# Linear attention with its projection copies on two engines, attention projections as row halves, a new order of turns, and six unused matmuls

### Which function is being tuned?

```python
h = tokenize(x, ...)                             # cross-attention of each 4x4 patch: 64 channels, 256 tokens an image
h = h + linear_attention(layernorm(h), ...)      # q, k centred and squared, kv = k2^T v, out = (v + q2 kv) W_out + b
h = h + ffn(layernorm(h), ...)

def ffn(x):                                      # the transformer block
    h = rmsnorm(x, ln1_w)
    q, k, v = h @ wq.T, h @ wk.T, h @ wv.T       # 4 query heads, 2 key heads, 16 wide
    q, k = rope(q), rope(k)                      # q * cos + rotate_half(q) * sin
    att = softmax(causal(q @ k.T / 4))
    x = x + (att @ v) @ wo.T
    flat = rmsnorm(x, ln2_w)
    weights = top2(softmax(flat @ router_w.T))   # 8 experts
    return x + sum(weights[e] * ((silu(flat @ w1[e].T) * (flat @ w3[e].T)) @ w2[e].T) for e in experts)
```

### What does the change do?

Stage b: the copies of the projections out of PSUM, scaled by the reciprocal deviation and with the bias added, are halved by image. VectorE keeps the first image's; ScalarE scales the second's and GpSimd adds the bias. The last sum into h2 goes from VectorE to GpSimd. The transpose of a group on TensorE is issued one step earlier. Stage c: the padded weight image is gone; a projection is two matmuls of 64 rows into two banks. The weights are scaled on ScalarE, later. VT has a third buffer. The turns of b and c alternate more finely. Two full-array matmuls go ahead of scores 1, 2 and 3 of the first group, into a bank that the next matmul starts anew.

```diff
@@ -879,11 +879,27 @@
+        def add_bias(t):
+            for j in range(2):
+                pool.wait_ge(S["second_scaled"], 4 * t + (2 * j + 2))
+                second = QKV[t % 3][:, 2 * j:2 * j + 2, :, 64:128]
+                b = bias[:].rearrange("p (b c) -> p b c", b=4).unsqueeze(1).broadcast_to([128, 2, 4, 64])
+                nc.gpsimd.tensor_tensor(second, second, b, ALU.add).then_inc(S["second_ready"], 1)
+
+        def add_values(t, u):
+            pool.wait_ge(S["o1_ready"], t + 1)
+            pool.wait_ge(S["voh_ready"], t + 1)
+            nc.gpsimd.tensor_tensor(h2[t][:], O1[:], VOH[u % 2][:], ALU.add).then_inc(S["h2_ready"], 1)
+
         def step(t, u):
...
             yield
+            if has(t):
+                add_bias(t)
             yield
+            if has(t - 2):
+                add_values(t - 2, u)
@@ -902,7 +918,8 @@
         def squares(t, u):
-            act.wait_ge(S["qkv_ready"], 8 * t + 8)
+            act.wait_ge(S["qkv_ready"], 4 * t + 4)
+            act.wait_ge(S["second_ready"], 2 * t + 2)
             wait(act, "scaled_ready", 2 * t)
@@ -917,6 +934,18 @@
                                      ACT.Copy).then_inc(S["kvd_ready"], 1)
+
+        def scale_second(t):
+            act.wait_ge(S["rstd_ready"], t + 1)
+            wait(act, "voh_ready", t - 2)
+            wait(act, "kv_mm", t - 2)
+            for j in range(2):
+                act.wait_ge(S["qkv_mm"], 2 * t + (j + 1))
+                for h in range(2):
+                    q = 2 * j + h
+                    nc.scalar.activation(QKV[t % 3][:, q, :, 64:128],
+                                         projected(t, j, 1)[:, 256 * h:256 * h + 256].rearrange("p (b c) -> p b c", b=4),
+                                         ACT.Copy, scale=RSTD[:, 2 * q + 1:2 * q + 2]).then_inc(S["second_scaled"], 1)
@@ -1022,7 +1054,7 @@
         def step(t, u):
-            if has(t):
+            if t == 0:
                 transpose_in(t, u)
@@ -1034,6 +1066,9 @@
                 fold_output(t - 2)
+            if has(t + 1):
+                transpose_in(t + 1, u + 1)
+            if has(t - 2):
                 outputs(t - 2)
@@ -1093,13 +1129,12 @@
                 for h in range(2):
-                    for i in range(2):
-                        q = 2 * j + h
-                        nc.vector.scalar_tensor_tensor(
-                            QKV[t % 3][:, q, :, 64 * i:64 * i + 64],
-                            projected(t, j, i)[:, 256 * h:256 * h + 256].rearrange("p (b c) -> p b c", b=4),
-                            RSTD[:, 2 * q + i:2 * q + i + 1], bias[:].rearrange("p (b c) -> p b c", b=4),
-                            ALU.mult, ALU.add).then_inc(S["qkv_ready"], 1)
+                    q = 2 * j + h
+                    nc.vector.scalar_tensor_tensor(
+                        QKV[t % 3][:, q, :, 0:64],
+                        projected(t, j, 0)[:, 256 * h:256 * h + 256].rearrange("p (b c) -> p b c", b=4),
+                        RSTD[:, 2 * q:2 * q + 1], bias[:].rearrange("p (b c) -> p b c", b=4),
+                        ALU.mult, ALU.add).then_inc(S["qkv_ready"], 1)
@@ -1115,14 +1150,11 @@
-        def finish(t, u):
+        def finish(t):
             dve.wait_ge(S["out_mm"], t + 1)
...
             nc.vector.tensor_tensor(tiles(O1[:]), tiles(pOUT[:]), each(RQ[:]), ALU.mult).then_inc(S["o1_ready"], 1)
-            dve.wait_ge(S["o1_ready"], t + 1)
-            dve.wait_ge(S["voh_ready"], t + 1)
-            nc.vector.tensor_tensor(h2[t][:], O1[:], VOH[u % 2][:], ALU.add).then_inc(S["h2_ready"], 1)
@@ -1242,7 +1274,7 @@
         nc.gpsimd.memset(eps_rms[:], RMS_EPS).then_inc(S["prep_pool"], 1)
-        for k in range(2):
+        for k in range(3):
             nc.gpsimd.memset(VT[k][:], 0.0).then_inc(S["prep_pool"], 1)
@@ -1315,11 +1347,15 @@
     def scalar(act):
-        act.wait_ge(S["consts_loaded"], 64)
-        nc.scalar.activation(ident_b[:], c("ident", 128), ACT.Copy).then_inc(S["prep_act"], 1)
-        for k, half in enumerate(mask_raw):
-            nc.scalar.activation(mask_b[:, k], half[:], ACT.Copy).then_inc(S["prep_act"], 1)
-        act.wait_ge(S["prep_pool"], 4)
+        def prepare():
+            act.wait_ge(S["consts_loaded"], 64)
+            for a, b in ((384, 448), (0, 128), (128, 256), (256, 384)):
+                nc.scalar.activation(w_in[:, a:b], wsb[:, C_W["w_in"] + a:C_W["w_in"] + b], ACT.Copy,
+                                     scale=w("ln1_w", 1)).then_inc(S["prep_act"], 1)
+            nc.scalar.activation(ident_b[:], c("ident", 128), ACT.Copy).then_inc(S["prep_act"], 1)
+            for k, half in enumerate(mask_raw):
+                nc.scalar.activation(mask_b[:, k], half[:], ACT.Copy).then_inc(S["prep_act"], 1)
+            act.wait_ge(S["prep_pool"], 5)
@@ -1364,8 +1400,8 @@
             act.wait_ge(S["v_mm"], t + 1)
-            wait(act, "pv_mm", 3 * (t - 1))
-            nc.scalar.activation(VT[u % 2][:, :, :, 0:16], pA[:, 0:256].rearrange("p (q g f) -> p q g f", q=4, g=4),
+            wait(act, "pv_mm", 3 * (t - 2))
+            nc.scalar.activation(VT[t % 3][:, :, :, 0:16], pA[:, 0:256].rearrange("p (q g f) -> p q g f", q=4, g=4),
                                  ACT.Copy).then_inc(S["vt_ready"], 1)
@@ -1418,20 +1456,23 @@
         pe.wait_ge(S["consts_loaded"], 64)
-        pe.wait_ge(S["prep_act"], 3)
-        pe.wait_ge(S["prep_dve"], 7)
...
             if t == 0 and n == 0:
+                pe.wait_ge(S["prep_act"], 7)
                 pe.wait_ge(before["ht_ready"], GROUPS)
                 pe.wait_ge(before["hsq_ready"], GROUPS)
-                pe.wait_ge(before["qkv_ready"], 8 * GROUPS)
+                pe.wait_ge(before["qkv_ready"], 4 * GROUPS)
+                pe.wait_ge(before["second_scaled"], 4 * GROUPS)
             if n == 0:
...
             wait(pe, "exp_ready", 12 * t + (n - 2))
+            if t == 0 and 0 < n < 4:
+                for _ in range(2):
+                    nc.tensor.matmul(pS[n % 3][:], ident_b[:], mask_b[:, 0, :], start=True, stop=True)
             nc.tensor.matmul(pS[n % 3][:], ident_b[:], mask_b[:, min(part, 1), :], start=True, stop=False)
@@ -1497,28 +1538,30 @@
             if t == 0:
-                pe.wait_ge(before["qkv_ready"], 8 * GROUPS)
+                pe.wait_ge(before["qkv_ready"], 4 * GROUPS)
+                pe.wait_ge(before["second_scaled"], 4 * GROUPS)
             wait(pe, "ks_ready", 2 * t)
...
         def use_v(t):
+            if t == 0:
+                pe.wait_ge(S["prep_act"], 4)
             pe.wait_ge(S["urt_ready"], t + 1)
-            wait(pe, "kc_ready", 2 * t)
+            wait(pe, "ks_ready", 2 * t)
             wait(pe, "rl_ready", t - 2)
...
-        def project(dst, i, which, done):
-
-            nc.tensor.matmul(dst[:], w_img[:, i, 128 * which:128 * which + 128], URT[:], start=True, stop=True).then_inc(S[done], 1)
-
-        def use_q0(t):
-            project(pB, 0, 0, "q_mm")
-
-        def use_q1(t):
+        def project(which, done):
+
+            for dst, r in ((pB, slice(0, 64)), (pA, slice(64, 128))):
+                last = nc.tensor.matmul(dst[:], w_in[r, 128 * which:128 * which + 128], URT[r, :], start=True, stop=True)
+            last.then_inc(S[done], 2)
+
+        def use_q(t):
             pe.wait_ge(S["vt_ready"], t + 1)
-            project(pA, 1, 0, "q_mm")
+            project(0, "q_mm")
@@ -1533,27 +1576,20 @@
-        def use_k0(t):
+        def use_k(t):
             pe.wait_ge(S["qc_ready"], 2 * t + 2)
-            project(pA, 0, 1, "k_mm")
-
-        def use_ks0(t):
             wait(pe, "x1_ready", t - 1)
-            project(pB, 0, 2, "k_mm")
-
-        def use_k1(t):
-            pe.wait_ge(S["kc_ready"], 2 * t + 1)
-            project(pA, 1, 1, "k_mm")
-
-        def use_ks1(t):
-            pe.wait_ge(S["ks_ready"], 2 * t + 1)
-            project(pB, 1, 2, "k_mm")
+            project(1, "k_mm")
+
+        def use_ks(t):
+            pe.wait_ge(S["kc_ready"], 2 * t + 2)
+            project(2, "k_mm")
...
             if has(t + 2):
-                pe.wait_ge(S["kc_ready"], 2 * t + 6)
+                pe.wait_ge(S["ks_ready"], 2 * t + 6)
             transpose_four(pA, XR, "ft_mm")
@@ -1675,19 +1702,19 @@
         def rotate_query(t, u, i):
-            dve.wait_ge(S["q_mm"], 2 * t + (i + 1))
+            dve.wait_ge(S["q_mm"], 2 * t + 2)
             wait(dve, "scores_ready", 12 * (t - 1))
...
         def key_cos(t, i):
-            dve.wait_ge(S["k_mm"], 4 * t + (1 if i == 0 else 3))
+            dve.wait_ge(S["k_mm"], 4 * t + 2)
             wait(dve, "kr_ready", 2 * t + (i - 1))
-            with_table(KC[i][:], pA[:], "rope_kc").then_inc(S["kc_ready"], 1)
+            with_table(KC[i][:], (pB, pA)[i][:], "rope_kc").then_inc(S["kc_ready"], 1)
         def key_sin(t, i):
-            dve.wait_ge(S["k_mm"], 4 * t + (2 if i == 0 else 4))
+            dve.wait_ge(S["k_mm"], 4 * t + 4)
             wait(dve, "kr_ready", 2 * t + (i - 1))
```

(39 more changed lines are left out.)

### What does the profiler show before the change?

One profiled execution on the slowest core, in us unless ns is written; L12 is line 12 of the kernel. 1 busy time (PEld: TensorE's weight loads), 2 busy tenths in 40 slices (PEclk: granted clock), 3 DMA queues, 4 the chain that ended last, 5 costly groups with the idle time before them and its releaser, 6 DMA issues. The chain is left out here.

```text
span 591.8 us, 11216 instructions; the slowest of 8 cores (582.9 to 591.8 us)
## 1 busy us (share of the span) xinstructions
PE 500.4 (85%) x4064; PEld 288.2 (49%) x4076; DVE 388.7 (66%) x755; ACT 309.7 (52%) x688; POOL 256.4 (43%) x238
## 2 busy tenths in 40 slices
PE   1787988988889666648899899999985989999997
PEld 0343554545444335643766666757662434444443
DVE  2655888988999786766448448487655585454543
ACT  3676677867744323420347437557574435443442
POOL 0046667567222022231125326365656375655551
PEclk9999999999999785865679679999976999999999
DMA  8960033030000002000200000103900137575510
GB/s 234 340 221 2 1 144 133 13 143 1 3 1 3 0 2 87 1 1 0 75 0 2 1 1 1 37 2 73 197 9 0 44 75 156 137 155 118 119 37 19
DMA packets 17175, 38.29 MB, mean 65 GB/s; under 512 B 6624, under 2 KB 6880, under 8 KB 16096
## 3 DMA queue, kind: packets, MB, share of 16 engines
q1 hardware_dynamic: 17120, 37.57, 23.9%
HBM read 34.29 MB, written 1.18 MB: 60 GB/s over the span
## 5 line engine op out<-in xcount | busy, mean ns | idle before, releaser
L2041 PE MATMUL bank<-h,d_wsb 64*128 64x512 f32 x176 | 89.7, 636 | 12.3 <-DVE d_hidden L2099 9.4
L1998 ACT ACTIVATE d_silu<-bank 128x512 f32<-128x512 f32 x88 | 52.4, 597 | 78.9 <-PE bank L2042 70.2
L1253 POOL TENSOR_TENSOR c_pr<-c_pr,c_rsum 128x512 f32<-128x512 f32 x48 | 50.3, 1049 | 82.3 <-DVE c_rsum L1648 82.0
L1350 ACT ACTIVATE c_pr<-bank,c_mx 128x128 f32<-128x128 f32 (+1 forms) x128 | 52.3, 422 | 54.0 <-DVE c_mx L1641 53.9
L2042 PE MATMUL bank<-d_gate_slots,d_wsb 64*128 64x512 f32 x128 | 67.0, 646 | 0.0
L2099 DVE TENSOR_TENSOR d_more_hidden<-d_silu,bank 128x512 f32<-128x512 f32 x56 | 38.2, 686 | 34.9 <-ACT d_silu L1998 34.5
L1641 DVE TENSOR_REDUCE c_mx<-bank 128x2 f32<-128x512 f32 (+1 forms) x48 | 32.6, 684 | 38.9 <-PE bank L1446 25.8
L630 DVE TENSOR_TENSOR a_prod<-bank,a_q 128x512 f32<-128x512 f32 x64 | 43.8, 685 | 15.5 <-PE bank L534 15.0
L388 ACT ACTIVATE a_wbc<-bank 128x512 f32<-128x512 f32 x64 | 34.6, 593 | 35.2 <-PE bank L556 35.2
L2041 PEld LDWEIGHTS bank<-h,d_wsb 64*128 64x128 f32 x176 | 30.1, 191 | 46.2 <-DVE d_hidden L2099 18.9
L638 DVE TENSOR_TENSOR a_vw<-bank,a_wbc 128x512 f32<-128x512 f32 x64 | 43.4, 678 | 4.1 <-ACT a_wbc L388 1.9
(11 more groups left out here) (245 smaller groups left out, 1165.8 us busy)
## 6 DMA issues: line engine op xcount, KB each, us to landing
a_x<-in_x SPq DMA_DIRECT2D x4, 2048.0 KB, 13.2
d_gate_slots<-gate_lines SPq DMA_DIRECT2D x16, 512.0 KB, 9.0
a_early<-in_x SPq DMA_DIRECT2D x3, 2048.0 KB, 29.3
d_gate_slots<-gate_lines SPq DMA_DIRECT2D x16, 252.0 KB
a_early<-in_x SPq DMA_DIRECT2D x4, 512.0 KB, 11.0
h<-c_ft SPq DMA_DIRECT2D x16, 128.0 KB, 2.4
d_gate_slots<-gate_lines SPq DMA_DIRECT2D x8, 168.0 KB
d_wsb<-in_wd SPq DMA_DIRECT2D x1, 1056.0 KB, 5.6
```

The costliest lines, as they stand in the source:

```text
L1253: nc.gpsimd.tensor_tensor(p, p, each(RSUM[n % 4][:, 0:segments], 512 // segments), ALU.mult).then_inc(S["probs_ready"], 1)
L1350: last = nc.scalar.activation(PR[n % 4][:, o], pS[n % 3][:, o], ACT.Exp, bias=MX[n % 3][:, b:b + 1], accum_out=SUM[n % 4][:, b:b + 1])
L1998: nc.scalar.activation(SG[k][:], pH1[own(t, n)][:], ACT.Silu).then_inc(S["silu_ready"], 1)
L2041: nc.tensor.matmul(pH1[own(t, n)][:], wsb[gate_rows, cols], F2[u][gate_rows, :], start=True, stop=True)
```

### How long did it take before?

| what | before |
|---|---|
| time, median of 3 runs | 591.62 us (586.83 to 592.87) |
| profiled execution, its own time | 593.64 us |
| its span, slowest core (all cores) | 591.8 us (582.9 to 591.8) |
| PE busy (TensorE, matmul) | 500.4 us, 85% |
| DVE busy (VectorE) | 388.7 us, 66% |
| ACT busy (ScalarE) | 309.7 us, 52% |
| POOL busy (GpSimd) | 256.4 us, 43% |
| granted TensorE clock, mean of that core | 0.907 |

### What was predicted before the run?

VectorE was taken to pace linear attention from 200 us, TensorE to be busy over 98% at full clock in 360 to 400 us; 7 + 4.9 + 7.7 - 2.7 = 17 us, counted as 14, gave 577.5 us (566 to 589).

### Did it help?

Run time went up by 3.5%.

The kernel after is slower: 612.62 us (median of 4 runs) against 592.25 us (median of 4). The ratio is 1.0351, with a 95% interval of 1.0285 to 1.0417.

A forecast was written before the change was run, and what follows sets the result against it.

The forecast's parts named there:

- Linear attention off VectorE, finer turns: Linear attention: half the scaled copies and the h2 sum leave VectorE, attention's statistics start earlier; 7 us gained, not 10.
- Projections of the first group: Causal attention, first group: overlapping row halves take away half of the projections' 9.7 us, 4.9 us gained.
- Projections of the three other groups: Causal attention, three later groups: row halves save 6 x 0.43 = 2.6 us in each, 7.7 us gained.
- New slots and waits: Projections and rotations of causal attention: the prediction's sum has no term for their new slots and waits.
- Six unused matmuls: First group's scores: at most 3.7 us lost, 2.7 us if they overlap, unless they raise the clock sooner.
- Something slower: Longer ScalarE and GpSimd chain holds turns and thinner TensorE work drops the clock, 310 to 420 us: about 598 us; 0.08.
- row halves overlap: Read from the expert stage: row halves start together, 0.43 us after the last pair, so projection halves overlap too.

### Why was the prediction wrong?

The prediction was 577.5 us (566 to 589) with 0.78 for faster; measured were 612.62 us against 592.25, slower by 3.5%. The main cause is the projections as row halves. They take about half of the projections' time on TensorE out of each attention group (three pairs, each 1.13 us instead of about 2 us), and with that work gone the granted clock stays at 0.50 for long stretches: on one core for 27 and then 41 of the 48 us of a group. With the row halves alone, the kernel before took 627.62 us instead of 592 (ratio 1.0613). With nothing but its row halves issued twice, half of them for nothing, the kernel after took 602.45 us instead of 612.62.

- **Linear attention off VectorE, finer turns: 7 us gained.** The step was right in kind and too small in size. The first score maximum came 11.0 us sooner. With the old order of turns it was 4.0 us sooner, so the relief gave about 4 us and the order 7 us.
- **Projections of the first group: half of 9.7 us, 4.9 us gained.** Wrong: nothing was gained. With the row halves alone, the first maximum came at 290.5 us against 289.7 us. There TensorE waits for the rotations on VectorE between the pairs, 1.39 and 2.44 us on core 3, where it waited 0.78 and 1.92 us before; what the shorter matmuls save, the waits behind them partly take back.
- **Projections of the three other groups: 18 passes x 0.43 us, 7.7 us gained.** This is the step that failed, in sign. It took the clock as given, since 360 to 400 us ran at 1.00 with TensorE busy over 98%. But those very passes helped to keep it there. From the first maximum to the last choice before took 187.5 us, after 219.5 us, and with padded projections in the kernel after 202.7 us.
- **New slots and waits, at nothing in the sum.** Both halves of a projection now end together in two banks, and rotations move a slot back. With these slots but projections of 128 rows, the kernel before took 605.64 us instead of 592.47, and its two slowest cores had a fall of the clock of 27 us that the other six lacked. A wait of 0.87 us for the last rotation, ahead of the transposes at a group's end, comes only with the row halves in these slots: padded, or with the row halves issued twice, no core has it. It is not what the clock needs to fall: six of the eight cores of the kernel after have long falls without it.
- **Six unused matmuls: 2.7 us lost, unless they raise the clock.** The exception came true. Without them the kernel after took 622.29 us, so they save 9.7 us. Like padding, they add matmul work and raise the clock (0.880 with them by the core medians, 0.852 without).
- **Something slower: 598 us, if thinner work on TensorE dropped the clock in 310 to 420 us.** Its half on thinner work is the mechanism that ruled, and the chance given to slower (0.08) was far too small. Its other half, a longer chain through ScalarE and GpSimd that holds each turn, did not come: attention began 11.0 us sooner. It was sized at ten microseconds at half clock; measured were 145 us at half clock against 90, so 55 more. If all of that time is bound by the clock, half the pace costs about 27 us (an estimate), and the head start of 11 us pays for a part of it.

That row halves overlap was read rightly: four passes take 1.13 us at full clock, where two of 128 rows took 1.02 us (a pass is half of an fp32 matmul). The Trainium skill says so too, in "TensorEngine Tiling (Array Packing)", section "Key Properties": different tiles can load weights and multiply in parallel. The trace agrees, with 1.13 us. What it buys is time on the array, and here this was worth less than the clock.

What stays open: no run has the new linear attention and turns with the old slots and 128-row projections, so whether they alone would beat 592 us is not known. With padded projections the kernel after starts attention 9 us sooner than before and still makes its last choice of experts 6 us later (483.4 against 477.2 us). Its clock in 280 to 300 us is 0.50 on core 3, and the new slots are in it; the parts of this were not measured one by one. Nor is it shown whether the added work holds the clock by itself or by the timing that it changes.

### What carries over to other kernels?

Where the profile shows TensorE at full clock in a stage of thin matmuls, treat that clock as a result of the work that stands there: before taking matmul work out, price the stage at half clock, and try the old amount of work (padded, or issued twice) beside the lean form. Read the granted clock and the number of matmuls in a window, not the busy share: 20.00 of 20 us busy held 86 matmuls at 0.50, and 19.71 us held 148 at 1.00. A shorter matmul in front of a wait for another engine gained nothing here (290.5 against 289.7 us to the first score maximum). And look at every core: the long falls came at other places on core 3 than on six of the others.

### What did the runs show of the hardware that was not expected?

- The clock stayed at 0.50 for 27 us on end while TensorE was recorded busy 19.53 of 20 us (360 to 380 us, core 3, kernel after). Being busy did not lift it; with more matmul work, the row halves issued twice, the same stretch ran at 1.00. The next fall, from about 402 us, lasted 41 us.
- Six unused matmuls, 1.06 us for the first pair at half clock and 0.60 us for the next at full clock (core 3), changed the time of the kernel by 9.7 us: from the first maximum to the last choice it took 219.5 us with them and 233.9 us without.
- All eight cores lost: their clocks lay between 0.847 and 0.855 with the row halves alone, and between 0.906 and 0.929 before.
